# Expert biases added from a spread table by VectorE, a scatter moved into the second expert layer, and gate weights held stationary

**Profiler page.** The page is one execution under the profiler, slowest core; times in us unless marked ns, Lnnn a source line. Parts: engine busy times, 40 slices in busy tenths (PEclk is TensorE's granted clock), DMA queues, the critical chain, the costliest instruction groups (busy, mean ns, idle before and its releaser), DMA issues. The chain is left out here.

```text
span 8544.1 us, 114189 instructions
## 1 busy us (share of the span) xinstructions
PE 5992.5 (70%) x20290; PEld 3702.7 (43%) x20291; DVE 3966.5 (46%) x11102; ACT 1286.7 (15%) x3711; POOL 4509.9 (53%) x4694
## 2 busy tenths in 40 slices
PE   4723887878845826664558767867677677677798
PEld 4722333333324714433447653336344344344576
DVE  6572445454451045667761015554444445445333
ACT  2201000000001211220012220002101001001333
POOL 1774776767727524766746116740674674673000
PEclk9999656555557968876777886559777777777899
DMA  0001334343335722332321433320332332332000
GB/s 29 2 2 53 104 105 105 105 104 104 104 79 186 239 60 87 104 85 83 104 70 29 146 116 104 104 70 0 112 105 58 113 105 57 115 105 55 14 15 22
DMA packets 427361, 718.08 MB, mean 84 GB/s; under 512 B 131403, under 2 KB 277918, under 8 KB 427230
## 3 DMA queue, kind: packets, MB, share of 16 engines
q0 software_dynamic: 211936, 512.30, 22.0%
q1 hardware_dynamic: 215294, 204.22, 7.7%
HBM read 643.62 MB, written 72.57 MB: 84 GB/s over the span
## 5 line engine op out<-in xcount | busy, mean ns | idle before, releaser
L882 PE MATMUL bank<-ag_rows,ag_hot 128*128 128x256 f32 x5824 | 2830.4, 600 | 898.6 <-DVE ag_hot L929 310.7
L882 PEld LDWEIGHTS bank<-ag_rows,ag_hot 128*128 128x128 f32 x5824 | 1274.6, 267 | 2414.2 <-issue 1054.3
L806 POOL DMA_INDIRECT ag_rows<-sage_table,ag_idx x1248 | 1183.9, 949 | 947.6 <-ACT ag_idx L791 583.4
L806 POOL DMA_INDIRECT ag_rows<-gcn_table,ag_idx x1248 | 1186.2, 951 | 524.9 <-issue 369.9
L939 DVE TENSOR_TENSOR ACC<-ACC,bank 128x256 f32 x1456 | 608.9, 418 | 1432.9 <-PE bank L882 1244.9
L939 DVE TENSOR_TENSOR ODD<-ODD,bank 128x256 f32 x1456 | 607.4, 417 | 442.3 <-PE bank L882 439.5
L200 POOL DMA_INDIRECT rec_dram_dst<-out_rec,slot x391 | 424.9, 1087 | 279.8 <-DVE slot L405 160.9
L806 POOL DMA_INDIRECT es_rows<-k_table,es_idx x416 | 394.5, 948 | 336.3 <-ACT es_idx L791 216.6
L929 DVE TENSOR_SCALAR ag_hot<-iota,rec_dst 128x128 f32<-128x128 f32 x2496 | 527.9, 300 | 37.0 <-issue 36.5
L806 POOL DMA_INDIRECT at_rows<-v_table,at_idx x416 | 394.8, 949 | 199.5 <-issue 120.0
L806 POOL DMA_INDIRECT ag_rows<-w_table,ag_idx x416 | 394.9, 949 | 192.4 <-issue 124.6
(11 more groups left out here) (433 smaller groups left out, 7817.8 us busy)
## 6 DMA issues: line engine op xcount, KB each, us to landing
rt_w<-in_L_ffn_w SPq DMA_DIRECT2D x132, 512.0 KB
rt_w<-in_L_ffn_Wd SPq DMA_DIRECT2D x36, 1024.0 KB
ag_rows<-gcn_table,ag_idx POOLq DMA_INDIRECT x1248
ag_rows<-sage_table,ag_idx POOLq DMA_INDIRECT x1248
rt_x<-L_sent SPq DMA_DIRECT2D x102, 128.0 KB
L_returned<-rt_out SPq DMA_DIRECT2D x102, 128.0 KB
sage_table<-T SPq DMA_DIRECT2D x3, 3200.0 KB
L_sent<-zeros SPq DMA_DIRECT2D x1, 8448.0 KB
```

The source lines that it names most:

```text
L806: nc.gpsimd.indirect_dma_start(rows[:, j * stride:j * stride + D], None, table[:, :], bass.IndirectOffsetOnAxis(ap=idx_ring[:, j:j + 1], a ...
L882: nc.tensor.matmul(c.bank[j % banks][:, 0:D], hot[:, q * P:(q + 1) * P], rows[:, q * D:(q + 1) * D], start=True, stop=True).then_inc(s["pr ...
```

**Old kernel.**

| | before |
|---|---|
| median of 3 runs | 8571.36 us |
| lowest, highest | 8548.83, 8573.58 us |
| the profiled execution, its own time | 8545.85 us |
| span of the profile | 8544.1 us |
| mean granted TensorE clock | 0.764 of full speed |
| busy: TensorE matmul / weight load | 70% / 43% of the span |
| busy: VectorE / ScalarE / GpSimd | 46% / 15% / 53% |
| `routed` of the first expert layer | about 2640 to 3020 us in the span |
| gate block of the second expert layer | about 4490 to 4687 us |
| `routed` of the second expert layer | about 4745 to 5048 us |

**Task.**

```python
def _L0_ffn_ref(x, gate_w, gate_b, w1, b1, w2, b2, gamma, beta):   # 16 experts, hidden 512
    gate_logits = x @ gate_w + gate_b
    topk_vals, topk_idx = jax.lax.top_k(gate_logits, K)            # K = 2
    topk_w = jax.nn.softmax(topk_vals, axis=-1)
    h = jax.nn.relu(jnp.einsum('bsh,ehf->bsef', x, w1) + b1)
    expert_out = jnp.einsum('bsef,efh->bseh', h, w2) + b2
    ...

def _L1_ffn_ref(x, W1, b1, Wg, bg, Wd, bd):                        # 8 experts, hidden 1024
    H = jax.nn.gelu(xf @ W1 + b1, approximate=False)
    probs = jax.nn.softmax((H @ Wg + bg) / TEMP, axis=-1)
    assign = jnp.argmax(probs, axis=-1)
    for e in range(Wd.shape[0]):
        y = H @ Wd[e] + bd[e]
        sel = (assign == e)[:, None]
        out = out + jnp.where(sel, probs[:, e:e + 1] * y, 0.0)
```

**Modification.** Three things are changed.

1. The biases of the second expert products are loaded once, spread over all 128 partitions (16 rows of 256 in the first layer, 2 MB written; 8 rows in the second, 1 MB). VectorE, which evicted the outcome with a copy, now adds the expert's row of that table in the same instruction. The one-row matmul and the bias load of each tile are gone.
2. The 151 indirect writes and the fetch move from the gate block of the second expert layer to GpSimd beside that layer's `routed`; the fetch is issued from GpSimd.
3. In the gate block the 8 gate columns are the stationary operand, and 320 tokens the moving one, in two halves. ScalarE takes the 8 x 320 results out and adds the gate bias, and five matmuls against the identity turn them back to tokens on partitions.

```diff
--- before.py
+++ after.py
@@ -130,6 +130,7 @@
             keys_turned scores_turned shares_turned scores_flat keys_flat shares_flat carried links row_sums""".split()
         self.arrived = [Signal(ctx, nc, f"arrived{j}", 0) for j in range(2 * HALF)]
+        self.brought = Signal(ctx, nc, "brought", 0)
         self.written = [Signal(ctx, nc, f"written{b}") for b in range(2)]
         self.all_counts = [*self.s.values(), *self.written]
 
@@ -218,6 +219,13 @@
     sp.wait_ge(c.s["scattered"].sem, c.s["scattered"].at(1))
     sp.dma_start(c.rec[order.name][:, :], order.dram.rearrange("(p t) c -> p (t c)", p=P)).then_inc(c.s["fetched"].sem, 16)
     sp.wait_ge(c.s["fetched"].sem, c.s["fetched"].at(16))
+
+
+def scatter_and_fetch(c, pool, order, t0, t1):
+
+    scatter(c, pool, order, t0, t1)
+    c.nc.gpsimd.dma_start(c.rec[order.name][:, :], order.dram.rearrange("(p t) c -> p (t c)", p=P)).then_inc(c.brought.sem, 16)
+    pool.wait_ge(c.brought.sem, c.brought.at(16))
 
 
 def sort_edges(c, x, both):
@@ -1510,7 +1518,7 @@
         c.arrived[n % len(c.arrived)].passed(16)
 
 
-def routed(c, tiles, expert_of, sent, returned, width, function, w2, b2, b1, w1=None, w1_here=None, aside=None, before=None):
+def routed(c, tiles, expert_of, sent, returned, width, function, w2, b2, b1, spread_b2, w1=None, w1_here=None, aside=None, before=None):
 
 
 
@@ -1520,7 +1528,7 @@
     nf = width // P
     nb = nf // 4
     shared = w1_here is not None
-    n_loads = 2 if shared else 3
+    n_loads = 1 if shared else 2
     slots_of_weights = (s["wa"], s["wb"], s["wc"])
     slots_of_rows = (s["xa"], s["xb"], s["xc"])
     per_round = ROUND // 3 * 16 * n_loads
@@ -1528,7 +1536,6 @@
         sb = c.scratch(ctx)
         w1_ring = w1_here if shared else sb("rt_w1", [P, 3 * KD * width], FP32)
         w2_ring = sb("rt_w2", [P, 3 * nf * D], FP32)
-        b2_ring = sb("rt_b2", [1, 3 * D], FP32)
         x_ring, xt_ring = sb("rt_x", [P, 3 * D], FP32), sb("rt_xt", [P, 2 * D], FP32)
         hid = sb("rt_hid", [P, 2 * nf * P], FP32)
         out = sb("rt_out", [P, 2 * D], FP32)
@@ -1560,8 +1567,7 @@
                         if later:
                             sp.wait_ge(s["outcome"].sem, s["outcome"].at(n - 2))
                         sig = slots_of_weights[r]
-                        pairs = [(w2_ring[:, r * nf * D:(r + 1) * nf * D].rearrange("p (k f) -> p k f", k=nf), at_expert(w2, e)),
-                                 (b2_ring[:, r * D:(r + 1) * D], b2[bass.ds(e, 1), :])]
+                        pairs = [(w2_ring[:, r * nf * D:(r + 1) * nf * D].rearrange("p (k f) -> p k f", k=nf), at_expert(w2, e))]
                         if not shared:
                             pairs.insert(0, (w1_ring[:, r * KD * width:(r + 1) * KD * width].rearrange("p (k f) -> p k f", k=KD),
                                              at_expert(w1, e)))
@@ -1612,10 +1618,9 @@
                     pe.wait_ge(s["outcome_used"].sem, s["outcome_used"].at(n - 1))
                     o = c.bank[6 + q][:, 0:D]
                     for k in range(nf):
-                        nc.tensor.matmul(o, hid[:, (q * nf + k) * P:(q * nf + k + 1) * P],
-                                         w2_ring[:, (r * nf + k) * D:(r * nf + k + 1) * D], start=(k == 0), stop=False)
-                    nc.tensor.matmul(o, c.ones[0:1, :], b2_ring[:, r * D:(r + 1) * D], start=False, stop=True)\
-                        .then_inc(s["outcome"].sem, 1)
+                        last = nc.tensor.matmul(o, hid[:, (q * nf + k) * P:(q * nf + k + 1) * P],
+                                                w2_ring[:, (r * nf + k) * D:(r * nf + k + 1) * D], start=(k == 0), stop=(k == nf - 1))
+                    last.then_inc(s["outcome"].sem, 1)
 
                 def body(i, left=ROUND + 2):
 
@@ -1671,11 +1676,11 @@
                 if before is not None:
                     before(v)
                 with v.Fori(0, tiles // ROUND) as i:
-                    for j in range(ROUND):
+                    for j, e in enumerate(experts_of_round(mybir.EngineType.DVE, i)):
                         n, q = i * ROUND + j, j % 2
                         v.wait_ge(s["outcome"].sem, s["outcome"].at(n + 1))
                         v.wait_ge(c.written[q].sem, c.written[q].at(i * (16 * ROUND // 2) + 16 * (j // 2)))
-                        nc.vector.tensor_copy(out[:, q * D:(q + 1) * D], c.bank[6 + q][:, 0:D])\
+                        nc.vector.tensor_tensor(out[:, q * D:(q + 1) * D], c.bank[6 + q][:, 0:D], spread_b2[:, bass.ds(e * D, D)], ALU.add)\
                             .then_inc(s["outcome_used"].sem, 1)
     for sig in slots_of_weights:
         sig.passed(tiles // 3 * 16 * n_loads)
@@ -1748,12 +1753,13 @@
         sent, returned = (c.dram(f"L0_{n}", [tiles * P, D], FP32) for n in ("sent", "returned"))
         b1 = sb("b1", [P, ne * nf], FP32)
         gamma, beta = sb("gamma", [P, D], FP32), sb("beta", [P, D], FP32)
-        load(c, [(b1[:, :], columns(a["L0_ffn_b1"])), (gamma[:, :], spread(a["L0_ffn_gamma"])),
+        b2 = sb("b2", [P, ne * D], FP32)
+        load(c, [(b1[:, :], columns(a["L0_ffn_b1"])), (b2[:, :], a["L0_ffn_b2"].rearrange("e d -> (e d)").partition_broadcast(P)), (gamma[:, :], spread(a["L0_ffn_gamma"])),
                  (beta[:, :], spread(a["L0_ffn_beta"]))])
         gate_logits(c, a["L0_ffn_gate_w"], a["L0_ffn_gate_b"], ne, logits)
         top_two(c, logits[:, :], ne, chosen[:, :], shares[:, :])
         route(c, chosen[:, :], 2 * G, ne, tiles, slot, expert_of, sent)
-        routed(c, tiles, expert_of, sent, returned, width, ACT.Relu, a["L0_ffn_w2"], a["L0_ffn_b2"], b1, w1=a["L0_ffn_w1"],
+        routed(c, tiles, expert_of, sent, returned, width, ACT.Relu, a["L0_ffn_w2"], a["L0_ffn_b2"], b1, b2, w1=a["L0_ffn_w1"],
                aside=lambda pool: scatter(c, pool, order, 0, EARLY), before=shifted(c, beta))
         scatter_passed(c, 0, EARLY)
         collect(c, slot, shares, 2, returned)
@@ -2355,29 +2361,25 @@
     with ExitStack() as ctx:
         sb = c.scratch(ctx)
         w1, b1 = sb("w1", [P, KD * width], FP32), sb("b1", [P, nf], FP32)
-        wg, bg = sb("wg", [P, nf * ne], FP32), sb("bg", [1, ne], FP32)
+        wg, bg = sb("wg", [P, nf * ne], FP32), sb("bg", [ne, 1], FP32)
         tiles = routed_tiles(NP, ne)
         slot, expert_of = sb("token_slot", [P, G], I32), sb("expert_of", [1, tiles], I32)
         sent, returned = (c.dram(f"L1_{n}", [tiles * P, D], FP32) for n in ("sent", "returned"))
         chosen, shares = sb("chosen", [P, G], FP32), sb("shares", [P, G], FP32)
+        b2 = sb("b2", [P, ne * D], FP32)
+        inner = ctx.enter_context(ExitStack())
+        sb = c.scratch(inner)
         hid = sb("hid", [P, nf * TOK], FP32)
         probs, small = sb("probs", [P, CH * ne], FP32), sb("small", [P, 8], FP32)
         best, where = sb("best", [P, CH * 8], FP32), sb("where", [P, CH * 8], U32)
+        across = sb("across", [ne, TOK], FP32)
         load(c, [(w1[:, :].rearrange("p (k f) -> p k f", k=KD), weight_view(a["L1_ffn_W1"])),
+                 (b2[:, :], a["L1_ffn_bd"].rearrange("e d -> (e d)").partition_broadcast(P)),
                  (b1[:, :], a["L1_ffn_b1"].rearrange("(f p) -> p f", p=P)),
                  (wg[:, :].rearrange("p (k f) -> p k f", k=nf), weight_view(a["L1_ffn_Wg"])),
-                 (bg[:, :], a["L1_ffn_bg"].unsqueeze(0))])
+                 (bg[:, :], a["L1_ffn_bg"].rearrange("(e o) -> e o", o=1))])
 
         with nc.Block() as block:
-            @block.gpsimd
-            def _(pool):
-                scatter(c, pool, order, EARLY, ES)
-                pool.sem_inc(s["scattered"].sem, 1)
-
-            @block.sync
-            def _(sp):
-                fetch(c, sp, order)
-
             @block.tensor
             def _(pe):
                 with pe.Fori(0, chunks) as i:
@@ -2391,12 +2393,16 @@
                                     xt[:, k, bass.ds(i * TOK + half * HT, HT)], start=(k == 0), stop=(k == KD - 1))
                             last.then_inc(s["hidden"].sem, 1)
                     pe.wait_ge(s["hidden_out"].sem, s["hidden_out"].at((i + 1) * (2 * nf)))
+                    for half in range(2):
+                        for k in range(nf):
+                            last = nc.tensor.matmul(c.bank[4 + half][0:ne, 0:HT], wg[:, k * ne:(k + 1) * ne],
+                                                    hid[:, k * TOK + half * HT:k * TOK + (half + 1) * HT],
+                                                    start=(k == 0), stop=(k == nf - 1))
+                        last.then_inc(s["score_ready"].sem, 1)
+                    pe.wait_ge(s["turned_out"].sem, s["turned_out"].at(i * 2 + 2))
                     for t in range(CH):
-                        o = c.bank[6][:, t * ne:(t + 1) * ne]
-                        for k in range(nf):
-                            nc.tensor.matmul(o, hid[:, k * TOK + t * P:k * TOK + (t + 1) * P], wg[:, k * ne:(k + 1) * ne],
```

(19 more changed lines are left out.)

**After the run.** New time over old: 0.9921, so faster.

| | before | after |
|---|---|---|
| median | 8572.47 us (8548.83 to 8575.42) | 8504.20 us (8475.46 to 8521.70) |
| ratio, with its 95% interval | | 0.9921 (0.9893 to 0.9949) |
| span of the profile | 8544.1 us | 8473.7 us |
| mean granted TensorE clock | 0.764 | 0.769 |

The kernel is faster by 68 us. In the pair of traces 70.4 us are gone, and four stretches account for them.

A forecast was written before the change was run, and what follows sets the result against it. TensorE was taken to bound the second layer's gate block (scatters gone) and tiles, weight loads the first layer's tiles. -21 - 25 - 10 + 13 = -43 us, about 2 more from the fetch: 8526 us, range 8490 to 8560.

The forecast's parts named there:

- the gate block of the second expert layer: Second layer's gate block: GpSimd and TensorE end nearly together (190 and 189 us); with scatters gone TensorE sets the end, gain 21 us.
- the spread tables: Both load blocks: 3 MB more loads with nothing running beside them, at 239 GB/s, cost 13 us.
- TensorE's half: Second layer's gate block: TensorE's gate part falls from 89.6 to about 69 us, with 320-column matmuls at 0.62 us.
- the block's end: End of the second layer's gate block: moving the fetch away gains about 2 us more.
- Second expert layer's tiles: Second layer's tiles: TensorE is busy 60.00 of 60 us, so the one-row matmuls leave the path whole, gaining 25 us.
- strongest counter-case: Second layer's tiles: scatters delay weight loads, some 40 us waiting; broadcast loads at half rate, 13 us more; ends near 8580.
- First expert layer's tiles: First layer's tiles: most time freed from bias matmuls becomes longer weight waiting; 10 us gained by the shorter way to next load.
- VectorE's addition: Outcome eviction in the tiles: the addition instead of the copy is hidden in VectorE's idle time; no size given.

**Why the prediction was right, and where its sum was off.**

The forecast was 8526 us in a range of 8490 to 8560, faster with a chance of 0.81. The kernel took 8504.2 us, 0.9921 of before (0.9893 to 0.9949). Direction and range held; the sum was short by 22 us, mainly since one term had half its size. The miss would have been larger but for luck: the four changed stretches gave 76.1 us where 45 were forecast (21.6 of the difference in the gate block, 7.2 in the price of the spread tables), and 5.7 us were lost in stages that the forecast left alone.

- **The main cause: the gate block of the second expert layer, forecast -23 us (21 and 2 for its end), measured -44.6 (197.1 to 152.5 us).** That TensorE and GpSimd both reached the end of this block, so that neither half of the change would gain there alone, was right: with the scatters put back the block took 197.0 us, with the old gate products put back 194.7, with both halves of the change 152.5 (and 152.7 in a second trace). The step that failed was the size of TensorE's half. It priced a 320-column matmul at 0.62 us, the mean of the rows before (99.3 us over 160), and left the 99.3 us of first-layer matmuls as they were. Those rows are a mean over two clocks. In the kernel before, the clock fell from 1.00 (its 2.4 GHz level) to 0.50 (1.2 GHz) within 2 to 5 us of the start of each stretch of 8-column gate matmuls and came back only inside the next chunk's first layer, so both were paid partly at half speed. With 8 gate columns stationary and 320 tokens moving the clock stayed at 1.00 once it was there: the first-layer matmuls took 90.1 us, the 80 gate matmuls 43.9 instead of 50 (0.55 us each), the 25 small ones 6.4 instead of 14, the handovers 3.0 instead of 5. TensorE's part of the block shrank by 42.4 us, and the rest of the 44.6 is the block's end, 2.2 us as priced.
- **How much of it is the clock.** At full clock the old form needs 2.20 us for 128 tokens (1.95 for its 16 records, the rest for the bias), 11.0 us a chunk; the new form needs 10.6, from its first gate matmul to the next chunk's start. So on equal clock the new form saves some 0.4 us a chunk, 2 us in all, and about 40 of the 42.4 us by which TensorE's part of the block shrank (188.6 to 146.2) are the granted clock, an estimate from these durations. A run shows it: the old form with 96 moving columns instead of 8, with every matmul and weight load kept, took 50.6 us for its 400 records instead of 76.6, the block 158.2 us instead of 194.7, and the whole kernel 33.8 us less.
- **What stood beside it did not matter to the clock.** With no scatter in the block and DMA at rest the clock fell just the same (1.00 in the first 4.4 us of a gate stretch, 0.51 in the next 11.9).
- The Trainium skill, "TensorE: Matmul & The Clock Gate", section "Why this matters for your kernels", advises against idle gaps between bursts of matmuls as what lowers the clock. The trace shows another way down: TensorE was busy in 16.00 of 16.00 us with the clock at 0.50. Here the measurement decides; a busy share of 100% is no sign of a full clock.
- **Second expert layer's tiles, forecast -25 us, measured -28.4 (302.3 to 273.9).** Right: TensorE was busy in 60 of 60 us before, so the one-row matmuls fell out of the path. The size was 3.4 us short because it was taken from their busy time of 25.0 us alone. A tile took 8.07 us before and 7.24 after, and 36 times the difference is 29.9 us, less 1.4 us of longer waiting for the first weights (3.6 to 5.0 us). With the biases changed alone this stretch took 273.2 us, with everything but the biases changed 303.7.
- **The forecast's strongest counter-case, moved scatters that hold up the weight loads, did not happen.** It was priced at some 40 us of waiting. The stretch takes 273.2 and 274.2 us in two kernels without the scatters and 273.4 to 273.9 in those with them, and in the kernel after the weights hold TensorE up for 5.0 us in all of it.
- **First expert layer's tiles, forecast -10 us, measured -8.9 in the first pair of traces.** The mechanism held in that pair: the 24.3 us of one-row matmuls that left 190 us of this stretch came back as 21.7 us more waiting for weights (25.2 to 46.9). The size is not settled, and that it came near the forecast is luck as far as these runs show. Five kernels with the same code there gave 356.1, 361.1, 361.6, 376.9 and 361.9 us, the last of them 373.7 in a second trace; the two with the old biases gave 370.8 and 374.3. What moves this stretch, by 11.8 us in one kernel and by up to 20.8 between kernels, is open, and it is part of why whole times differ by more than the steadier blocks do.
- **The spread tables, forecast +13 us, measured +5.8.** Three megabytes at 239 GB/s was a price for loads with nothing beside them. They came beside loads that left the DMA rate low: over the second layer's block it was 136 GB/s before and 213 after, and the block grew by 2.6 us (the first layer's by 3.2). The forecast had no term for the 2 us that `route` of the second layer takes longer wherever the tables are used.
- VectorE's addition costs what the copy cost (425 ns against 424) in its idle time, as forecast.

**What to carry to other kernels.**

Before pricing matmuls by the mean of a row, look at the granted clock over the stretch: the same 16 records cost 1.95 us at one level and 3.58 at the other, and the neighbours paid as well. Where a product has few output columns, try it with the small side stationary and the long side moving, or with more columns than are used: in a block of 194.7 us the first was faster by 42.2 us here, the second, with twelve times the columns, by 36.5. And where two engines end a block together, neither repair shows by itself (2.4 and 0.1 us), both together gave 44.6.

**What the runs showed of the hardware.**

- TensorE, busy without a gap, is granted half the clock in a stretch of 128x8 float32 matmuls with a full weight load each: 0.51 over 11.9 us, busy 11.90. With 128x96 matmuls in the same places it is 1.00.
- The price goes beyond the stretch: 64 records of the following matmuls took 19.03 to 20.28 us instead of 17.49, until the clock was back at 1.00.
- 151 indirect writes of GpSimd and a fetch beside tiles in which TensorE is busy all the time cost these tiles 1.4 us at most (303.7 against 302.3, one trace each).
